# Two contractions over the inner units reordered: slice by slice, three token tiles open at once, one wait for each slice

**Trace summary.** The page is one execution under the profiler, slowest core; times in us unless marked ns, Lnnn a source line. Parts: engine busy times, 40 slices in busy tenths (PEclk is TensorE's granted clock), DMA queues, the critical chain, the costliest instruction groups (busy, mean ns, idle before and its releaser), DMA issues. The chain is left out here.

```text
span 990.6 us, 14471 instructions
## 1 busy us (share of the span) xinstructions
PE 734.9 (74%) x5186; PEld 572.7 (58%) x5187; DVE 671.0 (68%) x1180; ACT 445.4 (45%) x758; POOL 294.9 (30%) x233
## 2 busy tenths in 40 slices
PE   4948999999999999999617315640293499999990
PEld 3436676676766687776406204520193399999980
DVE  6898989897979794245397899879817622222225
ACT  2424545546565635244354875864350122222223
POOL 2313234240404130000072670000110266666650
PEclk8557999999999999999855555555555599999995
DMA  7100000000000000000000000000090012121217
GB/s 223 38 24 1 25 0 25 1 25 1 25 1 1 1 0 1 1 1 1 1 1 2 1 1 2 2 1 0 16 307 35 21 51 64 59 64 60 57 38 286
DMA packets 17428, 36.13 MB, mean 36 GB/s; under 512 B 4831, under 2 KB 11751, under 8 KB 17248
## 3 DMA queue, kind: packets, MB, share of 16 engines
q1 hardware_dynamic: 12096, 25.31, 8.1%
q0 software_dynamic: 5280, 10.14, 3.6%
HBM read 25.99 MB, written 10.13 MB: 36 GB/s over the span
## 5 line engine op out<-in xcount | busy, mean ns | idle before, releaser
L2200 ACT ACTIVATE xT<-PS 128x256 f32<-128x256 f32 x55 | 21.1, 384 | 154.2 <-PE PS L2146 154.2
L399 POOL TENSOR_TENSOR rs<-vp,neghalf 128x3 f32<-128x3 f32 x16 | 18.7, 1170 | 217.7 <-DVE vp L883 210.4
L2173 PE MATMUL PS<-W,hT 128*128 x440 | 80.6, 326 | 0.0
L2129 POOL DMA_INDIRECT y_rows<-yb,rows_to x55 | 64.6, 1174 | 51.2 <-DVE yb L2249 37.2
L2249 DVE COPY yb<-PS 128x192 f32<-128x192 f32 x55 | 19.7, 358 | 88.6 <-PE PS L2173 88.6
L2173 PEld LDWEIGHTS PS<-W,hT 128*128 128x128 f32 x440 | 70.2, 190 | 0.1
L572 PE MATMUL PS<-hT,wkf 96*128 96x384 f32 x192 | 66.0, 502 | 1.3 <-ACT hT L764 1.3
L2123 POOL DMA_INDIRECT xb<-x_rows,rows_from x55 | 54.0, 981 | 40.8 <-POOLq L1800 24.4
L541 PE MATMUL PS<-xf,w 96*128 96x384 f32 x192 | 63.9, 489 | 0.0
L1266 PE MATMUL PS<-KMX,Qi 32*48 32x96 bf16 x768 | 17.0, 274 | 61.2 <-ACT LA L1357 25.1
L2159 PE MATMUL PS<-xT,Wb 128*128 128x128 f32 x440 | 59.9, 280 | 0.0
(11 more groups left out here) (347 smaller groups left out, 1846.9 us busy)
## 6 DMA issues: line engine op xcount, KB each, us to landing
yk<-y_rows SPq DMA_DIRECT2D x8, 576.0 KB, 7.8
W<-in_w SPq DMA_DIRECT2D x1, 3072.0 KB, 20.4
LA<-in_patches SPq DMA_DIRECT2D x7, 384.0 KB, 3.2
x_rows<-X SPq DMA_DIRECT2D x4, 576.0 KB, 18.9
out_dram<-H SPq DMA_DIRECT2D x4, 576.0 KB, 4.0
hc<-in_text SPq DMA_DIRECT2D x8, 192.0 KB, 2.4
W<-in_w SPq DMA_DIRECT2D x2, 768.0 KB, 9.3
W<-in_w SPq DMA_DIRECT2D x2, 512.0 KB, 13.7
```

Of the source, the lines that this page charges most:

```text
L2129: gp.indirect_dma_start(Y_rows, bass.IndirectOffsetOnAxis(blocks["to"][:, b:b + 1], 0), yb[:, b % 2, :], None, bounds_check=2 * B * T - 1, ...
L2173: mm = pe.matmul(PS[:, 6 + par, 0:C], hT[:, par, m * P:(m + 1) * P], W2[:, bass.ds(e * 4 + m, 1), :].rearrange("p a n -> p (a n)"), start= ...
```

**Old kernel.**

| | before |
|---|---|
| median of three (lowest, highest) | 991.36 us (988.91, 993.34) |
| the profiled execution: its own time, span of its trace | 992.4 us, 990.6 us |
| TensorE matmuls busy, whole span | 734.9 us (74%) |
| VectorE busy | 671.0 us (68%) |
| ScalarE busy | 445.4 us (45%) |
| TensorE busy in 150:200, 200:250, 250:300, 300:350 us | 47.31, 48.25, 48.27, 46.66 of 50 |
| VectorE busy in the same | 44.51, 43.38, 43.18, 43.14 of 50 |
| granted clock in the same | 1.00 |
| L592 (`mix_down`), matmul records | 288, 326 ns the median |
| L553 (`ffn_down`), matmul records | 288, 326 ns the median |
| idle time ahead of L553, ended by gelu (L775) | 0.5 us |

**Reference program.**

```python
# mixing block, second half
h = _ln(x, ln2_w, ln2_b)
kf = jnp.square(jax.nn.relu(h @ Wk_f.T))
x = x + jax.nn.sigmoid(h @ Wr_f.T) * (kf @ Wv_f.T)      # kf @ Wv_f.T: mix_down
...
# feed-forward block
h = jnp.einsum('bte,he->bth', x, W0) + b0
h = new_gelu(h)
out = jnp.einsum('bth,eh->bte', h, W1) + b1             # ffn_down
```

**Change tried.** Loops exchanged, a wait in front of each slice.

In both contractions the loop over the slices goes outside and that over the three token tiles inside, so three accumulations are open at once. The one wait for all six slices becomes six: for slice m, `mix_down` waits until m+1 squares are done, at least four, and `ffn_down` until m+1 gelus are done, at least two. Tile 1 shares its bank with tile 0, so only tile 0's first matmul carries the start flag of that bank.

```diff
                 def ffn_down(g):
-                    pe.wait_ge(s["gelu"], g * HCH + HCH)
                     if g == 0:
                         pe.wait_ge(s["w1_ready"], 3 * HCH)
                     if g == END:
                         pe.wait_ge(s["h2"], END)
-                    for j in range(3):
-                        for m in range(HCH):
+                    for m in range(HCH):
+                        pe.wait_ge(s["gelu"], g * HCH + max(m + 1, 2))
+                        for j in range(3):
                             mm = pe.matmul(slot(CLOSE)[:, j // 2, (j % 2) * 256:(j % 2) * 256 + C],
                                            gl[:, m, j * P:(j + 1) * P], w1[:, m, :],
-                                           start=m == 0, stop=m == HCH - 1)
+                                           start=m == 0 and j != 1, stop=m == HCH - 1, skip_group_check=True)
                     mm.then_inc(s["downf"], 1)
...
                 def mix_down(g):
-                    pe.wait_ge(s["relu"], g * HCH + HCH)
-                    for j in range(3):
-                        for m in range(HCH):
+                    for m in range(HCH):
+                        pe.wait_ge(s["relu"], g * HCH + max(m + 1, 4))
+                        for j in range(3):
                             mm = pe.matmul(slot(DOWN)[:, j // 2, (j % 2) * 256:(j % 2) * 256 + C],
                                            kf[:, m, j * P:(j + 1) * P], wvf[:, m, :],
-                                           start=m == 0, stop=m == HCH - 1)
+                                           start=m == 0 and j != 1, stop=m == HCH - 1, skip_group_check=True)
                     mm.then_inc(s["down"], 1)
```

**Predicted.** The prediction took TensorE, busy 93 to 98% of most first-half stretches, as the bound. 991.4 minus 11.1 for removed waits plus 1 for added waits gave 981.3 us; it predicted 981.5, range 977 to 988.

**After the run.** The kernel now needs 1.5% less time.

| | before | after |
|---|---|---|
| median (lowest to highest) | 992.35 us (988.91 to 994.22) | 976.75 us (974.79 to 979.36) |
| runs | 4 | 4 |
| ratio to before, 95% interval | | 0.9848 (0.9807 to 0.9890) |
| profiled execution, span | 992.4, 990.6 us | 979.36, 977.5 us |
| idle time of TensorE's matmuls ahead of L592, ended by L784 | 11.1 us in 6 waits | none |

The account below looks back on a forecast made before the run.

Parts of the forecast that it names:

- The wait lies on the path: First half, L592: key projection follows on TensorE without a wait, VectorE idles 5.27 us; turns shorten by the wait.
- TensorE was busy over 93%: First half, about 100 to 480 us: TensorE busy 93 to 98% of most stretches at 2.4 GHz, so following work moves up.
- The 1.7 us go whole: `mix_down` in the turn shown: starting at about 228.5, it waits for neither slice five nor six, saving 1.7 us.
- About 1 us for 80 added waits: Both contractions, eight groups: ten added waits each, mostly met when reached, 10 to 20 ns each, plus about 1 us.
- The strongest way to a slower kernel: Each of 80 added waits stops weight loads running ahead, 0.23 us each: 18.4 us, about 999 us; slower given 0.04.
- `ffn_down` is worth nearly nothing: Contraction on L553: it waits only 0.5 us in all, so its half of the change gains nearly nothing.
- part of the gain is given back at VectorE: First half: VectorE, busy 87 to 89%, could take back part of the gain; no size given.

**Why the prediction was right, and what it had too small.**

**The main cause.** The forecast was 981.5 us against 991.4 before, a gain of 9.9 us, with a range of 977 to 988; measured were 976.75 us in the median, 1.5% under the kernel before. That is a gain of 15.6 us and 0.25 us below the range, so the mechanism was right and the size too small. With `mix_down` alone changed, in a later comparison, the gain was 12.8 us (978.50 beside 991.32). What made the kernel faster is the earlier start of `mix_down`, the mixing block's last contraction. Before, it waited on TensorE until all six squared slices were there, 11.1 us in six waits; with a start at four slices and a wait for each later one, no such idle time is left, and a steady turn of the pipeline went from 45.26 to 43.39 us. With the loops exchanged but one wait for all slices the kernel took 991.25 us beside 991.32; with the old loop order and only the waits spread over the first tile it took 979.37 us. So the waits are the cause, and the new order adds at most 0.24 us in a turn.

**The wait lies on the path: right.** The argument was that TensorE goes from this contraction to the next projection without a wait and that VectorE stood idle 5.27 us for it. VectorE's idle time fell to 3.39 us, and the next turn's scan came 1.87 us earlier. With the start put off to the fifth slice 0.78 us of matmul idle time returned, and 0.94 us of the turn. The five turns from about 100 us on gave 8.35 us together (L925 at 103.09 to 330.31 before, 99.25 to 318.12 after), where their five waits had been 8.5. That TensorE was busy over 93% was the weaker half of the argument. The Trainium skill has a rule for this: "Perfetto Trace Analysis", section Identifying the Most-Contended Engine, holds matmul busy time a poor measure of how close TensorE is to its limit, and its section Optimization Strategy advises to go by the gaps and what ends them. The trace agrees: what counted was one gap of 1.7 us with a named releaser, and the busy time of 100 to 350 us rose from 238.75 to 246.17 us as it closed.

**The 1.7 us go whole: right, and slightly too small.** A steady turn gained 1.87. Before, the contraction on L592 started 1.70 us behind the end of the transposes ahead of it (228.52 to 230.22), with its first weight load at 230.21, so that this load lay behind the wait as well. After the change it starts at 221.75, 0.15 us ahead of the end of the transposes' row (221.90, a modelled end). Its start thus moved by 1.85 us, the turn by 1.87. The Trainium skill, "TensorE: Matmul & The Clock Gate", section Architectural detail, says that TensorE can pull weight loads ahead of matmuls in flight; the first weight load at 221.75, with the transposes' row running until 221.90, agrees with that.

**About 1 us for 80 added waits: too large, nothing of it shows.** The 10 to 20 ns for each came from no row. `mix_down` (L592) took 6.12 us in a steady turn with one wait and with six, `ffn_down` (L553) 6.04 and 6.02. The strongest way to a slower kernel, 0.23 us lost at each added wait and 18.4 us in all, didn't occur. A met wait cost nothing that the trace shows; only one that was reached too early did, 0.27 us of weight-load idle time where the old order reached the sixth slice too soon.

**`ffn_down` is worth nearly nothing: right.** With its old form and only `mix_down` changed the kernel took 978.50 us, with a turn of 43.40 us beside 43.39. The prediction also feared that part of the gain is given back at VectorE (it said busy 87 to 89% there; the table of the kernel before has 86 to 89). No steady turn shows that. One other does: in the second turn TensorE now waits 0.96 us for VectorE (L890 ahead of L463), and this turn shortened by 1.02 us only.

**What the sum left out: the clock.** In the kernel before, the first turn's wait of 2.64 us was followed by a stretch of `mix_down` at the lower clock (granted 0.61 on the mean of 92 to 96 us, after 1.00): 7.66 us instead of 6.12, a cost of 1.54 us that came on top of the wait. After the change this contraction took 6.12 us at 1.00. Not all of the 2.64 us was gained in that turn: the six-slice contraction ahead of it (L572) was at the lower clock for longer (11.48 us, before 10.71), so that `mix_down` started only 1.87 us earlier, counted from the turn's scan. The 1.87 and the 1.54 are the 3.36 us, within 0.05, by which the first turn became shorter. How long L572 is at the lower clock changed from trace to trace (10.26 to 11.48 us in six), so this part changes by chance from one execution to the next.

With the exchanged order and the single wait the clock fell twice, `mix_down` took 7.80 us in both of those turns, and one of them, the third, was longer than the same turn of the kernel before by just the 1.68 us. With the start at five slices the first turn's gap of 2.14 us had the same sequel, 7.69 us. So the waits cost more than their length in some turns, and in the two profiled executions a part of the gain beyond 11.1 us is that. This is read from the traces; no run tested it by itself. Nor is it shown that such falls make the spread of the runs: 13 runs of the kernel before lie within 5.1 us (989.76 to 994.83), but the four of the kernel after, whose trace has no such fall, also lie 4.6 us apart.

The Trainium skill, "TensorE: Matmul & The Clock Gate", section Loop structure matters more than you think, has as its bad case a long wait for a DMA ahead of every matmul, behind which the matmul runs at the lower clock. These traces show the same fall behind much shorter waits for ScalarE, of 1.72 to 2.64 us, though nine of ten gaps of about 1.7 us were followed by none.

**The account of the 13.1 us between the two spans:** about 0.5 ahead of the first turn, 3.4 in the first turn, 8.35 in the next five, 0.6 from there to the last projection on L635, 0.35 behind it. The first and the last two aren't traced to a cause. Together they are 1.45 us, less than the 4.6 us between four runs of one kernel. The 2.5 us from there to the 15.6 us of the medians are open too; the later comparison, with its 12.8 us, suggests that they are chance.

**What to carry to other kernels.**

Where a contraction waits once for all slices of its operand, let it start when the slices still missing will be done by the time that they are reached, and wait for each of them: first look whether its engine is idle at that wait, what ends it, and whether the next turn starts from it. Here four of six slices were enough: the start fell 0.06 us behind the fourth square (221.69), and waiting for the fifth gave 0.94 us of a turn back. The loop order that exists can stay if its first tile is long enough to cover the last slices; here it gave all but 0.24 us of 1.87 in a turn. A sibling of the same shape that doesn't wait (`ffn_down`, 0.5 us in all) gained nothing.

**What the runs showed of the hardware.**

- A short idle gap of TensorE can cost more than its length: behind gaps of 2.64, 2.14, 1.99 and 1.72 us the granted clock fell from 1.00 to 0.50, and a 6.12 us contraction took 7.66, 7.69, 7.80 and 7.80 us. The three longest were all in the first turn, so their length and their place can't be told apart; of ten gaps of about 1.7 us in later turns one had the sequel and nine had not. What decides is open.
- Semaphore waits that are met when they are reached cost nothing that can be seen between matmuls: ten more in a turn left `mix_down` at 6.12 us and `ffn_down` at 6.02 (6.04 before).
- Three accumulations open at once in two banks run at the same rate as one after the other: 6.12 us for 18 matmuls of 192 columns either way. Two of them share a bank, and only the first has the start flag. The Trainium skill, "PSUM — Partial Sum Buffer", section PSUM: the matmul accumulator, says that this flag clears the marks of the whole bank, so the second may not set it too; no run here tried the other form.
